# Identity products put into five pauses of TensorE, in a fused four-layer graph network

### Which function is being tuned?

```python
h = relu(layernorm(x)); x = x + elu((adj @ (h @ W * norm)) * norm + b)             # L0, norm = degree ** -0.5
h = relu(layernorm(x)); x = x + hyperbolic_attention(h, adj)                       # L1: log and exp maps, sigmoid gate
h = relu(layernorm(x))                                                            # L2: a message of each pair of nodes
msg = gelu(layernorm(h_j @ W1[:D] + h_i @ W1[D:] + b1))
x = x + layernorm(concat(h, sum_j(msg * adj)) @ W2 + b2)
h = relu(layernorm(x)); f = h                                                     # L3: four sublayers with skips
for i in range(4):
    f = concat(f, earlier features)      # from sublayer 2 on
    f = tanh(concat((f @ ws + bs) by l2norm(adj, 2), f @ wn + bn, (f @ wd + bd) by l2norm(adj, 1)) @ wu + bu)
x = x + f
```

### Which lines change?

A helper `stay_warm(bank, times)` multiplies `ident` by itself, with nothing that reads what it writes. It is called at five places with 24, 18, 10, 12 and 16 products. In `mix(a=1, g=0)` these are: 18 after `attention` and ahead of `turn_cols`; 16 ahead of `spread_norms(2)`, behind a new wait for `h3_kept`; and 24 ahead of item 3 of L3, behind a new wait for `owner_ready`. In `mix(g=1)` they are: 10 ahead of `spread_norms(0)`, and 12 between `spread_norms(1)` and `turn_features`. The banks written hold nothing that is still to be read. Nothing else changes.

```diff
--- before.py
+++ after.py
@@ -2112,6 +2112,11 @@
                     usual()
                     pe.sem_inc(sem["agg_done"], 1)
 
+            def stay_warm(bank, times):
+
+                for _ in range(times):
+                    nc.tensor.matmul(bank, ident[:], ident[:], start=True, stop=True, skip_group_check=True)
+
             def fold_weights(some):
 
                 pe.wait_ge(weights_in, N_WEIGHTS * 16)
@@ -2258,6 +2263,9 @@
                 def l3_items(some):
 
                     for i in some:
+                        if i == 3 and l1:
+                            pe.wait_ge(sem["owner_ready"], a + 1)
+                            stay_warm(bank_b[:, 0, 0:P], 24)
                         reduce_sd(i + 1)
                         if i + 2 < L3_ITEMS:
                             l3_sd(i + 2)
@@ -2439,7 +2447,8 @@
                     update()
                 if l1:
                     attention()
-                if l1:
+                    if l3:
+                        stay_warm(bank_a[:, 0, 0:P], 18)
                     turn_cols()
                 if l3:
                     turn_adjacency(2)
@@ -2451,8 +2460,12 @@
                     gate_logits(1)
                     pair_terms(1)
                 if l3:
+                    if not l1:
+                        stay_warm(bank_a[:, 0, 0:P], 10)
                     spread_norms(0)
                     spread_norms(1)
+                    if not l1:
+                        stay_warm(bank_a[:, 0, 0:P], 12)
                     turn_features()
                     if not l1:
                         spread_norms(2)
@@ -2462,6 +2475,8 @@
                     pair_terms(2)
                     gate_logits(3)
                 if l3 and l1:
+                    pe.wait_ge(sem["h3_kept"], g * 2 + 2)
+                    stay_warm(bank_c[:, 0, 0:P], 16)
                     spread_norms(2)
                 if l1:
                     pair_terms(3)
```

### Where does the old version spend its time?

One profiled execution on the slowest core, in us unless ns is written; L12 is line 12 of the kernel. 1 busy time (PEld: TensorE's weight loads), 2 busy tenths in 40 slices (PEclk: granted clock), 3 DMA queues, 4 the chain that ended last, 5 costly groups with the idle time before them and its releaser, 6 DMA issues.

```text
span 487.1 us, 8601 instructions; the slowest of 8 cores (483.7 to 487.1 us)
## 1 busy us (share of the span) xinstructions
PE 360.3 (74%) x2799; PEld 312.0 (64%) x2799; DVE 353.7 (73%) x1216; ACT 275.9 (57%) x736; POOL 200.2 (41%) x177
## 2 busy tenths in 40 slices
PE   1624274586466999685956499998789986599997
PEld 1424131475445899583546399997589975499996
DVE  3878778789989987868999828985989546842211
ACT  4632394897236865275854944436577539666432
POOL 6012123621453995422766111312389743672110
PEclk9965555699569999896777789999999999689999
DMA  6384000001002110000000000005321000000001
GB/s 136 90 230 133 2 0 1 0 7 44 0 1 80 66 55 5 6 1 0 1 0 1 1 1 2 0 2 151 95 66 66 3 5 0 1 2 1 1 1 43
DMA packets 20874, 15.85 MB, mean 33 GB/s; under 512 B 3984, under 2 KB 17936, under 8 KB 20816
## 3 DMA queue, kind: packets, MB, share of 16 engines
q1 hardware_dynamic: 20816, 15.16, 11.2%
HBM read 13.97 MB, written 1.18 MB: 31 GB/s over the span
## 4 chain that ended last, share of the span: by engine, by line
PE 50%; DVE 24%; ACT 8%; issue 5%; DVEq 4%; DMA 4%; SPq 3%; POOL 1%; ACTq 0%
PE n_bank_d L2007 7%; PE n_bank_d L2200 4%; PE n_bank_d L2201 4%; PE n_bank_d L2202 4%; PE n_bank_b L1984 4%; PE n_bank_c L1984 3%; PE n_bank_c L2202 3%; PE n_bank_c L2201 2%; PE n_bank_c L2200 2%; DMA all_W<-in_L_gnn_W 2%; PE n_bank_d L2014 2%; PE n_bank_a L2027 2%; DMA v_spread<-slot_rows 2%; PE n_bank_b L2327 2%; DVE n_bank_a L1431 2%
## 5 line engine op out<-in xcount | busy, mean ns | idle before, releaser
L563 POOL TENSOR_TENSOR v_prstd<-v_pvar,all_neg_half 128x8 f32<-128x8 f32 x22 | 38.8, 1762 | 41.9 <-DVE v_pvar L1427 41.9
L655 POOL TENSOR_TENSOR v_fT_low<-v_fT_whole,v_fT 128x256 fp32r<-128x256 f32 (+1 forms) x26 | 20.6, 793 | 72.4 <-ACT v_fT L833 72.4
L557 POOL TENSOR_TENSOR v_diag<-v_value,all_ident 128x512 f32<-128x512 f32 x40 | 41.2, 1049 | 3.1 <-PE n_bank_d L2014 3.1
L1838 DVE TENSOR_TENSOR v_sd_low<-v_sd_whole,v_sd 128x512 fp32r<-128x512 f32 x16 | 13.5, 846 | 39.0 <-ACT v_sd L818 39.0
L885 ACT ACTIVATE v_msg<-n_bank_a 128x512 f32<-128x512 f32 x44 | 25.3, 592 | 26.7 <-PE n_bank_a L2027 22.7
L2007 PE MATMUL n_bank_d<-v_diag,v_msg 128*128 128x128 f32 x320 | 39.8, 278 | 0.0
L2200 PE MATMUL n_bank_c<-all_l_w,v_fT 128*128 128x256 f32 x112 | 39.7, 354 | 0.0
L2007 PEld LDWEIGHTS n_bank_d<-v_diag,v_msg 128*128 128x128 f32 x320 | 37.6, 192 | 0.4
L2202 PE MATMUL n_bank_c<-all_l_w,v_fT_low 128*128 128x256 f32 x112 | 32.7, 292 | 0.0
L2201 PE MATMUL n_bank_c<-v_l_w_low,v_fT 128*128 128x256 f32 x112 | 32.6, 291 | 0.0
L1431 DVE SCALAR_TENSOR_TENSOR n_bank_a<-n_bank_b,v_prstd,all_bc_L_gnn_g 128x128 f32<-128x128 f32 x96 | 26.0, 351 | 3.8 <-POOL v_prstd L563 3.3
(11 more groups left out here) (387 smaller groups left out, 1272.6 us busy)
## 6 DMA issues: line engine op xcount, KB each, us to landing
v_spread<-slot_rows SPq DMA_DIRECT2D x20, 256.0 KB, 3.1
v_adj<-in_adj SPq DMA_DIRECT2D x8, 256.0 KB, 5.4
v_adj_l<-in_adj SPq DMA_DIRECT2D x8, 256.0 KB, 4.2
v_ring<-in_x SPq DMA_DIRECT2D x2, 512.0 KB, 7.7
out_x<-v_xout SPq DMA_DIRECT2D x8, 128.0 KB, 1.9
v_wu<-in_L_gnn_wu SPq DMA_DIRECT2D x4, 192.0 KB, 2.9
v_spread<-over_rows SPq DMA_DIRECT2D x2, 256.0 KB, 3.0
all_W<-in_L_gnn_W SPq DMA_DIRECT2D x2, 128.0 KB, 9.2
```

What stands on the lines that cost most here:

```text
L557: nc.gpsimd.tensor_tensor(diag[step % 2][:, some], value[:, some, rank:rank + 1].broadcast_to((P, HALF, D)), ident[:].rearrange("p (a d) - ...
L563: nc.gpsimd.tensor_tensor(prstd[:, step % 2], pvar[:], minus_half, ALU.pow).then_inc(sem["prstd_ready"], 1)
L655: return nc.gpsimd.tensor_tensor(low, whole, high, ALU.subtract)
```

### How fast was the old version?

| | |
|---|---|
| time, median of 3 runs | 491.73 us (490.44 to 493.18) |
| the profiled execution | 488.83 us, span of its slowest core 487.1 us (all cores 483.7 to 487.1) |
| mean granted clock of TensorE, by core | 0.845 to 0.855 |
| busy, PE / VectorE / ScalarE / GpSimd | 360.3 / 353.7 / 275.9 / 200.2 us |
| chain that ended last, by engine | PE 50%, VectorE 24%, ScalarE 8%, issue 5% |

### Faster or slower?

The kernel now needs 0.75% more time.

The changed kernel took 495.38 us, median of 8 runs (494.1 to 496.95), and the kernel before 492.29 us beside it. The ratio is 1.0075, with a 95% interval of 1.0046 to 1.0103: slower by 0.75%. The ratio is taken over the faster of the chip's two states alone, which leaves out one execution of the kernel before, of 506.89 us; the two medians as they stand would give 1.0063. The profiled execution took 496.95 us, the longest of the eight.

What follows compares the result with a forecast made beforehand. In both stages VectorE and ScalarE were taken to bound the first half, TensorE the second. Savings summed to 5.5 us, of which 4.3 us was taken, giving 487.4 us, 8 times in 10 between 484.0 and 492.0 us.

Steps and rivals of the forecast that it cites:

- a sum of 5.5 us: Middle and last stages: all counted savings together, of which 4.3 us was taken as reaching the end.
- The work fits into the pauses and costs nothing: The 24, 18 and 10 products fit pauses of 6.94, 5.41 and 3.13 us; nothing counted for the 16.
- 2.5 us at item 3, ahead of the first stretch bound by TensorE: Middle stage, 277.93 to about 283 us: 5 us of slow-clock work would take 2.5 us, saving 2.5 us.
- 0.5 us in the first half of that stage: Middle stage: turn_cols would take about 1.1 us, not 1.97, but VectorE bounds that part, so 0.5 us saved.
- 1.5 us of clock at the restart of the items: Last stage, slow run from 426.47 us: 1.5 us saved if the 2.20 us pause ahead no longer drops the clock.
- 1 us of a shorter way there: Last stage, ahead of the slow run: a shorter way there, say 1 us, since VectorE sets most of it.
- The other side: The 16 and 24 products start late or run slow, outlast pauses and delay VectorE: 495 us; chance of slower 0.10.

Runs made afterwards that it cites:

- one by 60: Changed kernel with four products as one of 512 columns, 60 instructions ahead of slots(1) instead of 232: 493.26 us, ratio 1.0022 to the kernel before.
- all five later kernels: The changed kernel (495.38 us), it with 24 waits (491.61) or wide products (493.26), the kernel before with waits for products (495.87) or last-stage products only (494.15).

### Why was the prediction wrong: the products' own work was costed, not their place in the code?

The prediction was 487.4 us, faster by 4.3 us, from a sum of 5.5 us that the products would save, most of it TensorE time at the lower clock. The kernel took 495.38 us, slower by 0.75% (0.46 to 1.03%).

**The main cause** is an instruction fetch that the change exposed. The 58 products in the middle stage put 232 more instructions ahead of the second L2 loop (the one of group 1), in which nothing else was changed. At its end TensorE branches to its last steps; there it now runs one MATMUL of aggregate_overflow, stands for 2.0 to 2.8 us by core while the next 16 KB block of its program is brought in, and then goes on at the lower clock: 15 MATMULs in 6.27 us where 16 took 3.62. The loop's stage rose from 57.0 to 61.7 us, mean of the cores; that is 4.7 of the 5.4 us by which TensorE's last instruction came later in the two profiled executions. The proof is by two kernels. With all 80 products and 24 instructions more, which do nothing but make the shift 256 instructions, the kernel took 491.61 us against 491.81 us before (ratio 0.9998), and the pause was gone. With 232 instructions that do nothing and no product at all, it took 495.87 us (ratio 1.0087), and the pause was there. So the work of the products cost nothing like this, and their number did.

**The second part of the miss** is that the gain did not come either. With the pause gone the kernel still took 491.61 us and not 487.4. So of the 8.0 us between forecast and result the pause is 3.8 us, and the other 4.2 us are gains that were counted and not had; they are told point by point below.

The Trainium skill, on the page "Runtime: NRT & Kernel Launch", section "Instruction fetch mechanics", says that an engine's program is refilled in blocks of 16 KiB, 256 instructions, fetched in sequence, that crossing a border is mostly hidden, and that a taken branch breaks the sequence. The trace agrees on the 16 KB (0.48 MB in 29 packets), and on the 256 nearly: over the ten packets from 218.8 to 387.4 us, ahead of the branch, the slowest core has 2,586 instructions of TensorE. The shift by 256 restored the time, as a border every 256 instructions has it, and so did one by 60. Right behind a taken branch crossing the border was not hidden here, but cost 2.0 to 2.8 us.

**It could have been seen.** The kernel before had this pause already, at the end of the first L2 loop, in the timeline of TensorE:

```profile
197.69 0.39 PE L2027 MATMUL n_bank_a<-v_be_part,all_ones 128*128 128x512 bf16 x1 [0.39 <-DVE n_bank_a L1431]
200.29 5.38 PE L2014 MATMUL n_bank_d<-v_over_weight,v_msg 128*128 128x256 f32 x16 [2.21 <-issue]
```

TensorE waits 2.21 us for nothing that is shown, and the MATMULs take 5.38 us and not 3.62. The second loop was free of it, and I did not ask what set the two apart.

Point by point:

- *The work fits into the pauses and costs nothing.* Right for the work itself, not for its place in the program. The 24 products took 5.52 us (5.3 was said) in the pause of 6.9 us, the 18 took 4.26 (4.0 was said). The 16, with the new wait ahead of them, moved the function behind them (pair_terms(3)) later by 2.6 us, but that held up nothing: from the start of the stage to count_owners it is 44.0 us where it was 43.8. The 12 were given no pause in the prediction; they lay in one of 3.03 us.
- *2.5 us at item 3, ahead of the first stretch bound by TensorE, and 0.5 us in the first half of that stage.* The direction was right and the size too large. From count_owners to support(0) the stage gained 1.5 us in the mean. Four cores gained 2.1 to 2.3 us, where the clock stayed up; on the other four, which gained 0.4 to 1.0 us, it fell to 0.50 at 282 to 284 us in the slowest core, within 4 us behind the restart. The 0.5 us of turn_cols did not appear: it ran in 1.09 us and not 1.97, and the stretch to count_owners was no shorter.
- *2.5 us in the last stage: 1.5 us of clock at the restart of the items, and 1 us of a shorter way there.* Wrong in sign: the stage took 66.1 us where it was 65.6, and 66.5 us with these 22 products alone, which took the kernel to 494.15 us (ratio 1.0036, 0.9999 to 1.0072). That this stage ends bound by TensorE at full clock was said without a row for it; it does, 39.00 of 39.00 us in the changed kernel. (The sum of 5.5 us needs both terms, though the expectation of the run with these 22 products alone speaks of 1 us.) The products filled most of the two pauses of 3 us, but not the one right ahead of the items. That one grew from about 2 us to between 2.75 and 3.55 us on six cores, and the clock was at 0.50 behind it as before. The way there became longer and not shorter on these six, 10.9 us from turn_features to the restart where it was 9.8: the quicker start brought GpSimd's subtraction between two of VectorE, which then took 2.4 us and not 1.3. On the other two cores GpSimd's subtraction was the one that took longer, the pause was 1.65 us, the clock stayed up behind it, and the stage took 64.2 us, so there the 1.5 us of clock came nearly in full. The six took 66.7 us. The Trainium skill, "SBUF — State Buffer", section "SBUF: two separate sides", says that a VectorE instruction with two operands in SBUF and a GpSimd instruction that reads SBUF lock a shared pair of ports for a whole instruction, and whichever is first makes the other wait. That fits: the added 1.1 us are near the 1.29 us of GpSimd's instruction. No run here kept the two apart by another way, so for the last stage this is read from the traces and not shown by an experiment.
- *The other side.* I gave 495 us, the right time, for products that outlast their pauses. They did not; what I named was not what happened.

Two steps failed. One is "these cost nothing", said of the products that fit into pauses: it priced what they do and not that each is four instructions in a program that is fetched in blocks, and that cost 3.8 us. The other is the sum of the gains, 5.5 us: the runs showed 1.5 us at item 3 where 2.5 were counted, nothing where 0.5 us were, and a loss of 0.5 us in the last stage where 2.5 us were. What stays open: the first L2 loop, whose code lies ahead of all the products, took 61.2 to 62.2 us in the mean in all five later kernels, against 60.8 us before; its own fetch pause differed between cores. And of the products as such, with the fetch out of the way, the ratio of 0.9998 (0.9963 to 1.0032) says only that they gain or lose less than 0.4%; the 4.3 us of the forecast would be 0.9%.

### What carries over to other kernels?

Instructions that cost no engine time still take room in the program. Where an engine leaves a loop or an if by a branch, look in its timeline at the first instructions behind it for a pause put down to "issue", in every loop, and again after each change that adds or takes away code ahead of it; a few instructions that do nothing are a cheap test, and one of products with wide operands does the same columns in a quarter of the room. Before filling pauses to keep the clock up, find the pause right ahead of the stretch that is bound by TensorE: in the last stage filling two earlier ones left the clock low behind the last one, on six cores of eight. And a granted clock that rises in the mean is no proof of a gain.

### What did the runs show of the hardware that was not expected?

- The place of the same code in the program moved this kernel by 0.75 to 0.9%, with no work added or taken away: 24 instructions more made it faster by 3.8 us (495.38 to 491.61 us), 232 more made it slower by some 4 us (491.81 to 495.87 us).
- A pause of 2.0 to 2.8 us in the middle of steady work was followed by the lower clock, so it cost 4.7 us and not 2.5.
- Unchanged code of the last stage ran in 64.2 to 64.8 us (with the fetch pause in the loop ahead of it) and in 65.5 to 65.6 us (without), so a stage's time can differ by 1 us with where in it the clock is low: without the pause it was low behind the restart of the items, with it it was not.
